# Four pairs of part buffers, row transfers ahead of low-rank ones, and the weight quantisation spread out ahead of the last K product

## What was changed

`FIRST` takes V6 ahead of K3. There are four pairs of part buffers for rows 12 to 15 and 24 to 31 (the new ones in the tiles of the attention numerators, `Al` and `Ah`), and five more row buffers in the tiles of the transposed numerators (`ATh`, `ATl`), used by rows 25 to 28 and 31. Rows 12 to 15 are normalised, split and sent for transposing earlier, and the low-rank transfers follow later. The kernel's scale is found during K2 and spread after V5, the quantising is spread over V5 to S0, and the low-rank weights are made on GpSimd instead of VectorE. Rows 23 to 28 are loaded, normalised and split in the last three steps of the first attention loop; 28 to 31 follow in the first four items of `SECOND`. ScalarE and GpSimd follow the same order.

```diff
-FIRST = tuple("t0 t1 t2 t3 K0 t4 V0 t5 V1 t6 Q0 t7 V2 t8 K1 t9 V3 t10 Q1 t11 V4 K2 V5 Q2 K3 "
-              "V6 S0 Q3 S1 V7 F0 S2 F1 F2".split())
+FIRST = tuple("t0 t1 t2 t3 K0 t4 V0 t5 V1 t6 Q0 t7 V2 t8 K1 t9 V3 t10 Q1 t11 V4 K2 V5 Q2 V6 "
+              "K3 S0 Q3 S1 V7 F0 S2 F1 F2".split())
 ...
     wo_st = rb[5]
+    rb += [at(f"rx{i}", [128, D], F32, ATh if i != 2 and i != 3 else ATl, (0, 4096, 0, 4096, 8192)[i])
+           for i in range(5)]
+    xhr += [at("xhr2", [128, D], BF16, Al, 0), at("xhr3", [128, D], BF16, Ah[0], 0)]
+    xlr += [at("xlr2", [128, D], BF16, Al, 2048), at("xlr3", [128, D], BF16, Ah[0], 2048)]
     iof = at("iof", [128, 128], I32, hTh, 0)
 ...
         if T < NB:
             return T % 6
-        return 2 + T % 2 if T in (28, 29) else T % 2
+        return T % 2 if T < 25 else (6, 7, 8, 9, 1, 0, 10)[T - 25]
+    def part_buf(T):
+        return T % 4 if T < NB or T >= 24 else T % 2
     def res_buf(T):
 ...
-    def turns(T):
-        return 2 * ((T - NPE) // 2 + 1)
+    def turned(e, T):
+        e.wait_ge(d_xT[T % 4], 32 * ((T - NPE) // 4 + 1))
+    def parts_free(e, T):
+        if T == 14:
+            e.wait_ge(g_w, 2)
+        elif T == 15:
+            e.wait_ge(g_w, 4)
+        elif T in (26, 27):
+            e.wait_ge(d_AT[3 if T == 26 else 2], 32 * 4)
+        elif T >= 16:
+            for U in range(T - 1, NPE - 1, -1):
+                if part_buf(U) == part_buf(T):
+                    turned(e, U)
+                    break
 ...
-            elif T >= 18:
+            elif 18 <= T < 25:
                 e.wait_ge(v_xr, T - 1 - NPE)
+            elif 25 <= T < 29:
+                e.wait_ge(p_av, 7)
+            elif T in (29, 30):
+                e.wait_ge(v_xr, T - 5 - NPE)
+            elif T == 31:
+                e.wait_ge(p_av, 8)
             e.dma_start(rb[k][:, :], x_hbm[rows(T), :]).then_inc(d_row[k], 16)
 ...
-            e.dma_start_transpose(xTh4[:, slot, :, :], xhr[T % 2][:, :]).then_inc(d_xT[T % 2], 16)
+            e.dma_start_transpose(xTh4[:, slot, :, :], xhr[part_buf(T)][:, :]).then_inc(d_xT[T % 4], 16)
             e.wait_ge(v_xr, T - NPE + 1)
-            e.dma_start_transpose(xTl4[:, slot, :, :], xlr[T % 2][:, :]).then_inc(d_xT[T % 2], 16)
+            e.dma_start_transpose(xTl4[:, slot, :, :], xlr[part_buf(T)][:, :]).then_inc(d_xT[T % 4], 16)
 ...
-                elif s == 0 and t >= 14:
-                    turn_rows(t + 9)
-                    load_rows(t + 11)
+                if s == 0 and t == 13:
+                    for U in range(25, 29):
+                        load_rows(U)
+                elif s == 0 and t == 14:
+                    for U in (23, 24):
+                        turn_rows(U)
+                        load_rows(U + 6)
+                elif s == 0 and t == 15:
+                    for U in (25, 26, 27):
+                        turn_rows(U)
+                    load_rows(31)
                 if t + 3 < NB:
                     turn_weights(T + 3)
                 if 1 <= t < NB - 1:
 ...
-            elif item == "Q1":
-                turn_rows(12)
+                if n in (10, 11):
+                    turn_rows(n + 2)
+                if n == 10:
+                    turn_low_rank(3)
+            elif item == "V4":
+                turn_rows(14)
             elif item == "K2":
-                turn_rows(14)
-            elif kind == "V" and n < 7:
+                turn_rows(15)
+            elif kind == "V" and n < 3:
                 turn_low_rank(n)
-                if n in (4, 5):
-                    turn_rows(2 * n + 5)
+            elif kind == "V" and n in (5, 6):
+                turn_low_rank(n - 1)
+            elif item == "K3":
+                turn_low_rank(6)
         load_rows(16)
 ...
         for i, item in enumerate(SECOND):
             kind, n = kind_and_number(item)
-            if kind == "V" and n < 15:
+            if i < 4:
+                turn_rows(28 + i)
+            if i in (2, 4):
+                turn_low_rank(7 + i // 2)
+            if i == 4:
+                load_residual(16)
+                load_residual(17)
+            if kind == "V" and 10 <= n < 15:
                 turn_low_rank(n)
-            if i < 2:
-                load_rows(28 + i)
-            if 1 <= i < 7:
-                turn_rows(25 + i)
-                if i < 3:
-                    load_rows(29 + i)
-                elif i < 5:
-                    load_residual(13 + i)
         turn_weights(16)
 ...
             if T == 0 and n == 0:
 ...
+            if T == 0 and n == 0:
+                e.wait_ge(g_bstk, 1)
 ...
-            elif item == "Q2":
+            elif item == "V5":
 ...
-                if T >= NPE + 2:
-                    e.wait_ge(d_xT[T % 2], 16 * turns(T - 2))
-                e.tensor_tensor(xlr[T % 2][:, :], rb[norm_buf(T)][:, :], xhr[T % 2][:, :],
+                parts_free(e, T)
+                e.tensor_tensor(xlr[part_buf(T)][:, :], rb[norm_buf(T)][:, :], xhr[part_buf(T)][:, :],
                                 Alu.subtract).then_inc(v_xr, 1)
 ...
-        def low_rank_weights():
-            e.wait_ge(d_b, 16 * 5)
-            e.tensor_scalar(b_st[:, :], b_st[:, :], scal[:, 0:1], None, Alu.mult).then_inc(v_b, 1)
 ...
-                elif s == 0 and t >= 13:
-                    low_rows(10 + t)
+                elif s == 0 and t == 13:
+                    low_rows(23)
+                    statistics(24)
                 if 0 < t < NB - 1:
                     gate(T + 1, 0)
+                if s == 0 and t == 13:
+                    low_rows(24)
+                elif s == 0 and t == 14:
+                    statistics(26)
+                    low_rows(25)
                 if t < NB - 1:
                     gate(T + 1, 1)
-                if s == 0 and t >= 13:
-                    statistics(11 + t)
+                if s == 0 and t == 13:
+                    statistics(25)
+                elif s == 0 and t == 14:
+                    statistics(27)
+                    low_rows(26)
+                    statistics(28)
+                    low_rows(27)
 ...
             elif kind == "V":
+                v_total(n)
                 if n == 4:
-                    low_rows(13)
-                v_total(n)
+                    low_rows(14)
                 if n < 4:
                     kernel_abs((0, 1, 3, 5)[n])
                 elif n == 4:
                     kernel_abs(7)
                     e.wait_ge(v_abs, 8)
                     e.tensor_reduce(kmaxc[:, :], km8[:, :], AX.X, Alu.max).then_inc(v_kmax, 1)
-                    statistics(15)
                 elif n == 5:
-                    kernel_scale()
-                    low_rows(15)
+                    spread_scale()
+                    e.wait_ge(v_scal, 2)
+                    quantize(0, 1)
+                    quantize(4, 2)
+                elif n == 6:
+                    quantize(2, 5)
             elif kind == "Q":
-                if n == 1:
-                    low_rows(12)
                 q_low(n)
                 if n < 2:
                     kernel_abs((2, 6)[n])
                 elif n == 2:
-                    spread_scale()
-                    e.wait_ge(v_scal, 2)
-                    for k, c in enumerate((0, 4, 1, 5)):
-                        quantize(c, k + 1)
+                    quantize(1, 3)
+                    quantize(5, 4)
             elif kind == "K":
+                if n == 2:
+                    kernel_scale()
                 k_low(n)
                 if n == 1:
                     kernel_abs(4)
                 elif n == 2:
-                    low_rows(14)
+                    low_rows(15)
                 elif n == 3:
-                    for k, c in enumerate((2, 6, 3, 7)):
-                        quantize(c, k + 5)
-                    scale_wo()
+                    quantize(6, 6)
             elif kind == "S":
                 row_max(n)
                 if n == 0:
-                    low_rank_weights()
+                    quantize(3, 7)
+                    quantize(7, 8)
+                    scale_wo()
                 elif n == 2:
                     statistics(16)
 ...
                 gate(n // 2, n % 2)
-            if i < 5:
-                statistics(27 + i)
-            if 1 <= i < 7:
-                low_rows(25 + i)
+            if i == 0:
+                statistics(29)
+                low_rows(28)
+            elif i < 3:
+                statistics(29 + i)
+                low_rows(28 + i)
+            elif i == 3:
+                low_rows(31)
         attention(1)
 ...
-                if n < 2 or n > 3:
+                if n < 2 or 4 <= n < 8:
                     normalize(n + 2)
+                elif n == 8:
+                    normalize(10)
+                    normalize(11)
+                elif n > 8:
+                    normalize(n + 3)
                 elif n == 3:
 ...
+        def low_rank_weights():
+            e.wait_ge(v_scal, 1)
```

(120 more changed lines are left out.)

## The program it belongs to

```python
xn = layernorm(x)                                   # x: (16, 2048, 1024) f32
q, k, v = xn @ w_q, xn @ w_k, xn @ w_v              # head width 128
h = softmax(q @ k.T / sqrt(128)) @ v * head_dim_mask
s = h @ w_o
scale = max(|kernel|) / 7                           # kernel: (1024, 1024)
w = clip(round(kernel / scale), -8, 7) * scale
g = silu(xn @ w + bias + (xn @ a) @ b)              # a, b: rank 16
out = x + s * g
```

## Baseline

| | |
|---|---|
| time, median of 3 runs | 655.86 us (654.09 to 696.82) |
| the profiled execution | 653.29 us |
| its span, slowest core | 651.6 us |
| the other cores' spans | 646.3 to 651.5 us |
| TensorE busy | 596.6 us (92%) |
| VectorE busy | 386.9 us (59%) |
| ScalarE busy | 274.1 us (42%) |
| GpSimd busy | 176.9 us (27%) |
| chain that ended last, TensorE's share | 77% |

### One profiled run, no edit

How to read it: one execution, slowest core, us unless ns; L and a number is a source line. 1 busy time by engine, 2 the same in 40 slices (tenths; PEclk the granted TensorE clock), 3 DMA queues, 4 the chain that set the end, 5 groups by cost and what they waited for, 6 DMA issues and landing times.

```text
span 651.6 us, 10368 instructions; the slowest of 8 cores (646.3 to 651.6 us)
## 1 busy us (share of the span) xinstructions
PE 596.6 (92%) x3380; PEld 332.5 (51%) x3427; DVE 386.9 (59%) x570; ACT 274.1 (42%) x371; POOL 176.9 (27%) x258
## 2 busy tenths in 40 slices
PE   3899919889999999999999589999999999999995
PEld 2566504444545545455554356555545455554553
DVE  4788555686766757667636441366656547564524
ACT  4555310636635446454623351345434433353310
POOL 3644311123212422123225441100311113111131
PEclk9999959899999999999999889999999999999999
DMA  8975340868798986898977764086756585565833
GB/s 235 265 239 174 84 80 1 198 100 166 188 208 203 202 189 164 192 196 193 204 193 213 176 148 69 9 134 94 184 130 164 128 180 154 132 162 130 192 106 121
DMA packets 199687, 102.65 MB, mean 158 GB/s; under 512 B 182946, under 2 KB 186018, under 8 KB 199636
## 3 DMA queue, kind: packets, MB, share of 16 engines
q1 hardware_dynamic: 195316, 86.27, 60.5%
q0 software_dynamic: 4320, 15.73, 6.0%
HBM read 40.12 MB, written 16.78 MB: 87 GB/s over the span
## 4 chain that ended last, share of the span: by engine, by line
PE 77%; DVE 6%; DMA 5%; issue 4%; ACT 3%; SPq 2%; POOL 2%; DVEq 0%; ACTq 0%; POOLq 0%
PE PS L481 16%; PE PS L480 15%; PE PS L497 4%; PE PS L499 4%; PE PS L498 4%; PE PS L459 4%; PE PS L461 4%; PE PS L460 3%; PE PS L391 3%; PE PS L438 3%; PE PS L393 2%; PE PS L396 2%; DMA rb<-x 2%; PE PS L482 2%; PE PS L516 2%
## 5 line engine op out<-in xcount | busy, mean ns | idle before, releaser
L481 PE MATMUL PS<-qk,xTl 128*128 128x512 bf16 x510 | 193.3, 379 | 1.1
L480 PE MATMUL PS<-qk,xTh 128*128 128x512 bf16 x491 | 186.1, 379 | 0.2 <-DVE rb L688 0.2
L1000 POOL TENSOR_TENSOR rb<-rb 128x1024 f32<-128x1024 f32 x31 | 72.5, 2340 | 270.3 <-DVE rb L695 270.2
L876 ACT ACTIVATE Af<-PS,nm 128x1024 f32<-128x1024 f32 x64 | 71.5, 1117 | 161.4 <-DVE nm L664 161.4
L671 DVE TENSOR_TENSOR Al<-Af,Ah 128x1024 bf16<-128x1024 f32 x64 | 78.3, 1225 | 95.6 <-ACT Ah L878 83.6
L891 ACT ACTIVATE rb<-PS,scal 128x512 f32<-128x512 f32 x64 | 44.1, 695 | 89.4 <-PE PS L482 71.2
L480 PEld LDWEIGHTS PS<-qk,xTh 128*128 128x128 bf16 x512 | 50.1, 98 | 59.2 <-issue 0.7
L481 PEld LDWEIGHTS PS<-qk,xTl 128*128 128x128 bf16 x512 | 50.1, 98 | 58.5
L661 DVE TENSOR_REDUCE mx<-PS 128x1 f32<-128x1024 f32 x64 | 75.3, 1216 | 0.4 <-PE PS L461 0.2
L688 DVE SCALAR_TENSOR_TENSOR rb<-rb,PS 128x512 f32<-128x512 f32 x64 | 42.6, 685 | 54.9 <-ACT rb L891 54.9
L878 ACT ACTIVATE Ah<-PS,nm 128x1024 bf16<-128x1024 f32 x64 | 71.4, 1115 | 0.0
(11 more groups left out here) (102 smaller groups left out, 757.2 us busy)
## 6 DMA issues: line engine op xcount, KB each, us to landing
rb<-x SPq DMA_DIRECT2D x64, 512.0 KB, 4.4
y<-rb POOLq DMA_DIRECT2D x30, 512.0 KB, 3.2
kst<-kern SPq DMA_DIRECT2D x8, 512.0 KB, 8.8
wk_st<-wk SPq DMA_DIRECT2D x1, 512.0 KB, 13.1
wv_st<-wv SPq DMA_DIRECT2D x1, 512.0 KB, 13.1
wq_st<-wq SPq DMA_DIRECT2D x1, 512.0 KB, 9.0
rb<-wo SPq DMA_DIRECT2D x1, 512.0 KB, 4.3
ATh<-Ah SPq DMA_TRANSPOSE x32, 4.4
```

The costliest lines, as they stand in the source:

```text
L480: e.matmul(bank(4 + n), xTh4[:, slot, c, :], q, start=c == 0, stop=False)
L481: e.matmul(bank(4 + n), xTl4[:, slot, c, :], q, start=False, stop=False)
L876: e.activation(Af[:, at], PS[:, at], Act.Exp, bias=by, scale=1.0, accum_out=as2[:, 2 * (T % 2) + h:2 * (T % 2) + h + 1])
L1000: e.tensor_tensor(rb[k][:, :], rb[k][:, :], rb[4 + T % 2][:, :], Alu.add).then_inc(g_out, 1)
```

## On the chip

The edit saved 3.2% of the run time.

The changed kernel took 634.23 us (median of four runs, 633.18 to 634.33). The ratio to the kernel before is 0.968, 95% interval 0.9651 to 0.9708; runs in which one die ran on a lower clock are left out of every ratio here. The profiled execution took 633.18 us, its span 631.5 us on the slowest core (626.1 to 631.5 us over the cores). The forecast was 629 us with a range of 620 to 642 us.

What follows compares the result with a forecast made beforehand. TensorE sets the time, busy 596.6 of 651.6 us, so only its idle stretches count: 16 to 17 us from the first and 9 to 10 net from the second, about 26 off 655, gave 629 us, range 620 to 642.

Steps and rivals of the forecast that it cites:

- the first term: TensorE's idle stretch at 81 to 98 us and its wait for the first numerators: 16 to 17 us saved, net.
- The counted losses: Against the first saving, some 2 us: S0 directly behind K3 waits for its split, and the kernel's maximum comes later.
- the second term: Between 358 and 391 us, TensorE's idle time, mostly for V totals, mostly removed by rows loaded ahead: 9 to 10 us net.
- its way to end on the other side: VectorE and ScalarE, waiting for rows 24 to 27 between last gates, stall TensorE: about 647 us; within 2% 0.11, slower 0.03.
- the first gap merely moving to V6: Other condition for ending not faster by 2%, about 647 us: the 81 to 98 us gap only moves to V6.

## Review

### Why the prediction was right in direction and 5 us too low

K, V, Q and S with a number are the items of `FIRST` and `SECOND` (K0 to K3 and V0 to V7 belong to the first sequence, K4 to K7 and V8 to V15 to the second); the numerators are those of the softmax.

**The main cause.** The change took the kernel from about 655 to 634.2 us (ratio 0.968) by closing TensorE's gap ahead of the first attention loop. There TensorE worked 3.0 of the 17 us from 81 to 98 us before and 14.9 after, and the first product of numerators with V started 19.7 us earlier of a span 20.1 us shorter. The kernel with this first part alone, the rows of the second sequence prepared as before, took 635.3 us (ratio 0.9703, against 0.968).

**What closed the gap: forecast right as far as it was run.** The forecast put it down to rows 13 and 15 standing behind low-rank transfers in one in-order queue and row 15 behind a part buffer, which held ScalarE, and through it V's total and the scale on VectorE. With pairs and queue order of before put back, 9.8 us of the gain went (644.26 us). With the old queue alone 4.3 us went, with two pairs alone 1.2 us, which is within the measurement's uncertainty. The two stand in for each other: either one frees part of the chain. The scale's wait of 7.7 us was indeed a consequence: put back late, with the transfers left early, it cost 3.0 us (637.35 us), and none of that as a wait for the scale; VectorE's quantising delayed the first numerators, and S1 waited 3.8 us. These pieces add up to 12.8 of some 19 us. How much of the rest goes only with several pieces at once was not run, and neither was V6 ahead of K3. For the latter the trace of the changed kernel shows next to no gain: row 15's last transfer, issued at 76.44 us, landed 4.9 us later, and V6 began at 81.31 us, so K3 in its place would have waited for rows at most 0.9 us on any core; and without V6 between K3 and S0, S0 now waits 2.1 us for K3's split.

**Size of the first term: too small by 3 us.** The forecast was 16 to 17 us for 19.7 measured on the slowest cores (18.5 on core 2, 19.2 averaged over the cores). The waits for the first numerators fell by 5.0 us, from 5.2 to 0.2, where 2 to 3 were expected. The counted losses came: S0, now right behind K3, waited 2.1 us for K3's split, and the kernel's maximum cost 0.7 us. Not counted were two stretches of lower clock, which about cancel on the slowest cores: before, 116 to 120 us, behind S1's wait of 3.1 us, at a granted clock of 0.58, and after, 92 to 96 us, behind S0's wait, at 0.57.

**The step that failed: the second term.** The forecast gave 9 to 10 us for loading and normalising rows 24 to 31 earlier: 9.5 us of idle time and 3 of clock in the old gap, less some 3 us for what would stay and for a delay of V8 by the rows put into the last attention steps. It measured about 1 us: from the last matmul of block 13's output product to K6 it was 61.2 us before and 60.9 us after, on the slowest cores, 0.3 us less, and on core 2 59.3 and 58.0 us, 1.3 less; with this part put back the kernel took 635.3 us, 1.1 us more. The waits that were to go did go (V totals 11.2 to 1.0 us). But the row work was put between the last gates on in-order engines, and on the slowest core TensorE waited 2.0 us for a gate, 4.0 us for block 13's gated outputs, and 2.3 us at V8; from the last of the 4.0 us on, from 318 to 326 us, the granted clock was 0.60. The forecast named this mechanism as its way to end on the other side, but took it for unlikely and for the main sum allowed only a small delay of V8. It happened; what the same sentence had beside it, the first gap merely moving to V6, did not. That the total came out only 5 us too low is in part luck: the first term was 3 us too small where the second was 8 to 9 too large.

With both gates of block 14 and block 13's gated outputs put ahead of row 24, the 2.0 and 4.0 us waits went, 3.2 us came in ahead of block 14's output product, and the kernel took 631.44 us; with GpSimd's residual add and block 14's gated outputs ahead of rows as well, 629.71 us (ratio 0.9609). So the order inside the engines accounts for some 4 to 5 us of the missing 8 to 9. In that last kernel rows still come late: V9 waited 6.2 us (5.4 to 6.2 over the cores) at the end of a chain that began with a store of 9.45 us beside five row loads. With the first part alone, where those loads do not leave together, the same store took at most 3.6 us. That the burst of loads makes the store slow is argued from these times; no run spread the loads alone.

The Trainium skill, "TensorE: Matmul & The Clock Gate", section "Architectural detail: the array is 16× 32×32, not 1× 128×128", says that ScalarE's and VectorE's queues are strict first-in first-out. The trace agrees: ScalarE's tanh for block 14's first gate ended at 305.63 us, and VectorE did that gate at 310.50 us, behind row 24's statistics.

### What to carry to other kernels

Moving work earlier on an in-order engine moves its waits earlier too: ahead of each moved instruction, look at what its data still waits for, and at what finished work for the bottleneck engine stands behind it, on every engine of the chain (here VectorE, then GpSimd, then the DMA queue's issuer). Put the work that the bottleneck engine waits for first, and only what has already landed behind it. Two remedies for one queue's blocking need not add up: here more buffers and another order cost 1.2 and 4.3 us when put back singly and 9.8 us together. Undo them one at a time and together before crediting either.

### What the runs showed of the hardware that was not expected

A split on VectorE that takes 1.22 us took 3.26 us at 302.66 us, beside a GpSimd add from 302.50 to 304.85 us; what is left behind the add's end, 1.07 us, is about one split alone.

```profile
302.50 2.35 POOL L1073 TENSOR_TENSOR rb<-rb 128x1024 f32<-128x1024 f32 x1 [10.12 <-DVE rb L724]
...
302.66 3.26 DVE L624 TENSOR_TENSOR xlr<-rb,xhr 128x1024 bf16<-128x1024 f32 x1 [0.31 <-ACT rb L886]
...
314.84 1.22 DVE L624 TENSOR_TENSOR xlr<-rb,xhr 128x1024 bf16<-128x1024 f32 x1 [3.67 <-ACT rb L886]
```

The Trainium skill, "SBUF — State Buffer", section "SBUF: two separate sides", says that VectorE and GpSimd share a port pair: of a VectorE instruction with two inputs in SBUF, as this split has, and a GpSimd one that reads SBUF, the one that starts first holds the pair for its whole length and the other is fully blocked. The trace agrees, with the 1.07 us left behind the add's end.

A short wait can cost TensorE its clock, and the same wait need not. In the changed kernel TensorE stood 2.1 us ahead of S0 (the first scores), after running without a gap since 76 us at full clock. On core 7 the stretch behind was granted 0.57, that is for most of it the lower of the two levels, 1.2 and not 2.4 GHz (stretch and length, then PE, PEld, DVE, ACT and POOL busy, clock, DMA share and GB/s):

```profile
92.00:96.00 4.00, 4.00 (x13) 1.42 (x11) 2.06 (x3) 0.00 (x0) 0.40 (x2) 0.57 0.08 16
96.00:100.00 4.00, 4.00 (x20) 1.80 (x19) 3.46 (x6) 1.98 (x3) 0.00 (x0) 1.00 1.00 248
```

At 0.57 of the clock, four microseconds do the work of 2.3: by this estimate the wait of 2.1 us cost about 1.7 us more. On core 0 a wait as long at the same place cost nothing more:

```profile
91.09 0.38 PE L495 MATMUL PS<-Kh,Qh 128*128 128x512 bf16 x1 [2.09 <-DVE Kl L636]
```

```profile
92.00:96.00 4.00, 4.00 (x20) 1.79 (x19) 3.50 (x5) 0.26 (x1) 0.00 (x0) 1.00 0.50 154
```

All eight cores had this wait (2.1 to 2.3 us). In the four microseconds behind it cores 2, 3, 5 and 7 were granted 0.57 or 0.58, cores 0, 1, 4 and 6 the full clock. So the cost of a wait of this length can't be read off its length.
